# Key stage unrolled with sums spread over two pairs and one maximum a pair; query division five slots later

**Profile.** The page is one execution under the profiler, slowest core; times in us unless marked ns, Lnnn a source line. Parts: engine busy times, 40 slices in busy tenths (PEclk is TensorE's granted clock), DMA queues, the critical chain, the costliest instruction groups (busy, mean ns, idle before and its releaser), DMA issues. The chain is left out here.

```text
span 1660.2 us, 25112 instructions
## 1 busy us (share of the span) xinstructions
PE 1386.4 (84%) x8834; PEld 1301.0 (78%) x8834; DVE 806.6 (49%) x1494; ACT 629.0 (38%) x1280; POOL 585.4 (35%) x402
## 2 busy tenths in 40 slices
PE   4799985898548886798888549899999999999994
PEld 4699984787536665797777449799999999999994
DVE  7670005666349994323665335523224455555551
ACT  2211115566239873113665412321113444444440
POOL 2147775566250000501111000011610566666653
PEclk9799995787669997898989769999999999999997
DMA  5254233112410002001224352110222777778764
GB/s 168 92 200 143 48 88 87 32 37 71 190 33 0 1 1 103 9 0 47 74 70 104 83 164 59 65 59 20 69 81 108 242 239 241 238 237 237 236 169 76
DMA packets 58866, 175.27 MB, mean 106 GB/s; under 512 B 27701, under 2 KB 34539, under 8 KB 49578
## 3 DMA queue, kind: packets, MB, share of 16 engines
q1 hardware_dynamic: 44231, 135.54, 24.8%
q0 software_dynamic: 14560, 38.69, 10.2%
HBM read 128.44 MB, written 45.57 MB: 105 GB/s over the span
## 5 line engine op out<-in xcount | busy, mean ns | idle before, releaser
L103 PE MATMUL bank<-room 128*128 128x256 f32 (+2 forms) x1092 | 316.4, 290 | 33.0 <-DVE mix_lo L1726 27.6
L104 PE MATMUL bank<-att_lo,room 128*128 128x256 f32 (+1 forms) x972 | 274.3, 282 | 0.0
L103 PEld LDWEIGHTS bank<-room 128*128 128x128 f32 (+1 forms) x1092 | 207.8, 190 | 34.1 <-DVE mix_lo L1726 28.3
L117 POOL DMA_INDIRECT edges<-set_pair,set_row x160 | 202.5, 1266 | 57.5 <-issue 45.5
L104 PEld LDWEIGHTS bank<-att_lo,room 128*128 128x128 f32 x972 | 185.0, 190 | 0.0
L1973 POOL TENSOR_TENSOR lo_d<-raw_d,room 128x2304 fp32r<-128x2304 f32 x19 | 109.8, 5781 | 164.5 <-ACT room L2124 164.5
L105 PE MATMUL bank<-room,lo_g 128*128 128x256 f32 (+1 forms) x486 | 137.6, 283 | 0.0
L105 PE MATMUL bank<-room,lo_u 128*128 128x256 f32 (+1 forms) x486 | 136.6, 281 | 0.0
L103 PE MATMUL bank<-room,unit_h_hi 128*128 128x384 f32 (+1 forms) x324 | 115.6, 357 | 13.2 <-POOL lo_d L1973 8.1
L104 PE MATMUL bank<-lo_d,unit_h_hi 128*128 128x384 f32 (+1 forms) x324 | 110.9, 342 | 0.0
L105 PE MATMUL bank<-room,unit_h_lo 128*128 128x384 f32 (+1 forms) x324 | 110.9, 342 | 0.0
(11 more groups left out here) (315 smaller groups left out, 3676.1 us busy)
## 6 DMA issues: line engine op xcount, KB each, us to landing
raw_d<-in_experts SPq DMA_DIRECT2D x19, 1152.0 KB
staging<-in_experts SPq DMA_DIRECT2D x19, 1152.0 KB, 6.6
raw_u<-in_experts SPq DMA_DIRECT2D x19, 1152.0 KB, 6.8
xn<-room SPq DMA_DIRECT2D x2, 3750.0 KB, 14.8
qk<-stage SPq DMA_DIRECT2D x4, 1875.0 KB
room<-xn POOLq DMA_DIRECT2D x2, 3750.0 KB, 17.0
staging<-in_w_pieces SPq DMA_DIRECT2D x6, 1152.0 KB, 13.1
att_raw<-o_f SPq DMA_DIRECT2D x30, 128.9 KB
```

The source lines that it names most:

```text
L103: pe.matmul(out, a_hi, b_hi, start=(k == 0), stop=False)
L104: pe.matmul(out, a_hi, b_lo, start=False, stop=False)
L117: pool.indirect_dma_start(m["edges"], bass.IndirectOffsetOnAxis(ap=row[:, u:u + 1], axis=0), pair[:, u, :], None).then_inc(m["scattered"][ ...
```

**Timings so far.**

- median of three runs: 1663.0 us (1660.28 to 1663.36)
- the profiled execution's own time: 1661.94 us
- its span: 1660.2 us, mean granted clock 0.904
- TensorE busy: 1386.4 us (84%)
- VectorE busy: 806.6 us (49%)
- ScalarE busy: 629.0 us (38%)
- GpSimd busy: 585.4 us (35%)

**Task.**

```python
xn = layernorm(x)
dash = d**-0.25 * data @ proj.T                  # data is q or k
diag = 0.5 * d**-0.5 * sum(data * data)
k_prime = ratio * (exp(dash - diag - max over all) + EPS)
q_prime = ratio * (exp(dash - diag - max of the row) + EPS)
context = k_prime.T @ v                          # and k_sum, the same with v = 1
out = (q_prime @ context) / (q_prime @ k_sum)
x = x + graph(xn) + out @ w_proj.T + b_proj      # then experts
```

**Change tried.** In keys the loop over pairs is written out; the projection comes transposed and paired from the host in one transfer, and its scaling is folded into the splits; one maximum is taken over both heads of a row, so one activation of 512 makes both exponentials; the square of k moves from GpSimd to ScalarE and the weighing of v from GpSimd to VectorE; the diagonal is one product a tile; the sums of a pair follow its features by 15 slots, two blocks a slot, each head in a bank of its own together with its plain sum; each head's sums are scaled as they are read. Edge columns: 84 in the norm stage, 76 in keys, none in adjacency. In queries the diagonal is spread over five slots, GpSimd loads and squares at other slots, and product and split of the division have lags 22 and 26 instead of 17 and 21.

```diff
-SENT_FIRST = [16] * 5 + [8]
-SENT_STEP = 9
-SENT_LAST = [9, 9]
+SENT_FIRST = [16] * 5 + [4]
+SENT = SENT_FIRST + [13] * 5 + [11]
@@ adjacency, gpsimd
-            for n in range(len(SENT_FIRST) + HP, len(sent)):
-                send_edges(pool, m, sum(sent[0:n]), sent[n], n % 2, n + 1, at[n % 2])
@@ keys
+    SUM_LAG = 15
+    HALF = NT // 2
+    PLAIN = [range(0, 4), range(4, 7), range(7, NT)]
...
+            for hp in range(HP):
+                n = len(SENT_FIRST) + hp
+                send_edges(pool, m, sum(SENT[0:n]), SENT[n], n % 2, n + 1, 16 * sum(SENT[n % 2:n:2]))
...
+            def square(hp):
+                if hp >= 2:
+                    act.wait_ge(diag_done, hp - 1)
+                act.activation(k_sq[hp % 2][:], k_in, ACT.Square).then_inc(k_sq_r, 1)
...
+            def exponential(g):
+                act.wait_ge(maxed, g + 1)
+                act.wait_ge(e_lo_r, g + 1)
+                act.activation(e_f[g % 4][:].rearrange("p j f -> p (j f)"), banks[g % 4][0:TP, :], ACT.Exp,
+                               bias=neg_max[g // NT % 2][:, g % NT:g % NT + 1]).then_inc(exped, 1)
...
+            def weigh(hp):
+                dve.wait_ge(weight_r, hp + 1)
+                dve.wait_ge(v_loaded[hp % 2], 32 * (hp // 2 + 1))
+                if hp:
+                    dve.wait_ge(v_lo_r, hp)
+                dve.tensor_tensor(v_w[:], v_in[hp % 2][:], weight[hp % 2][:].unsqueeze(3)
+                                  .broadcast_to([TP, NT, 2, DV]), ALU.mult).then_inc(v_w_r, 1)
...
+            for g in range(TILES):
+                hp, i = g // NT, g % NT
+                maximum(g)
+                if hp >= 1 and i == 1:
+                    pair_top(hp - 1)
+                if g >= 2:
+                    e_low(g - 2)
+                if hp >= 1 and i == 0:
+                    pair_maximum(hp - 1)
+                if hp >= 1 and i == 2:
+                    weigh(hp - 1)
+                if hp >= 1 and i == 4:
+                    value_lows(hp - 1)
+                if hp + 1 < HP and i == 8:
+                    low(hp + 1)
+                if i == NT - 1:
+                    shift_by_diagonal(hp)
+                    own_top(hp)
...
+            for g in range(TILES):
+                hp, i = g // NT, g % NT
+                if i == 0:
+                    pe.wait_ge(k_lo_r, hp + 1)
+                pe.wait_ge(exped, g + 1)
+                features(pe, m, banks[g % 4], k_hi[hp % 2], k_lo[hp % 2], i).then_inc(product, 1)
+                diagonal(hp, i)
+                if hp >= 1 and i % HALF >= 2:
+                    plain_sums(2 * (hp - 1) + i // HALF, PLAIN[i % HALF - 2])
+                if g >= SUM_LAG:
+                    sum_heads(g - SUM_LAG)
+                if hp >= 1 and i == 0:
+                    turn_top(hp - 1)
+                if hp >= 1 and i == 1:
+                    spread_top(hp - 1)
@@ queries
-    E_LAG, T_LAG, HI_LAG, LO_LAG, O_LAG, D_LAG, N_LAG = 1, 2, 3, 4, 5, 15, 21
+    E_LAG, T_LAG, HI_LAG, LO_LAG, O_LAG, D_LAG, M_LAG, N_LAG = 1, 2, 3, 4, 5, 15, 22, 26
...
-                if live(s, D_LAG + 2) and (s - D_LAG - 2) % NT == 0:
-                    n = (s - D_LAG - 2) // NT
+                if live(s, M_LAG) and (s - M_LAG) % NT == 0:
+                    n = (s - M_LAG) // NT
                     pool.wait_ge(parts_in, 64 * (n + 1))
...
-                if live(s) and s % NT == 8 and s // NT + 1 < HP:
-                    diagonal(s // NT + 1)
+                if live(s) and 4 <= s % NT <= 8 and s // NT + 1 < HP:
+                    diagonal(s // NT + 1, [2 * (s % NT - 4), 2 * (s % NT - 4) + 1])
```

More of the change, by code:

```diff
@@ L675, in _ @@
                       allow_small_or_imprecise_dtypes=True).then_inc(consts, 1)
-            sent = SENT_FIRST + [SENT_STEP] * HP + SENT_LAST
-            at = [16 * sum(SENT_FIRST[v::2]) + 16 * SENT_STEP * (HP // 2) for v in range(2)]
-            for n in range(len(SENT_FIRST) + HP, len(sent)):
-                send_edges(pool, m, sum(sent[0:n]), sent[n], n % 2, n + 1, at[n % 2])
-                at[n % 2] += 16 * sent[n]
             for v in range(2):
-                pool.wait_ge(m["scattered"][v], at[v])
+                pool.wait_ge(m["scattered"][v], 16 * sum(SENT[v::2]))
             pool.sem_inc(all_sent, 1)
@@ L937, in keys @@
         k_lo = [room[:, 2 * EW + (2 + i) * T:2 * EW + (3 + i) * T] for i in range(2)]
-        k_sq = keep("k_sq", [P, T], F32, ctx)
+        k_sq = [keep(f"k_sq{i}", [P, T], F32, ctx) for i in range(2)]
         v_in = [keep(f"v_in{i}", [TP, NT, 2, DV], F32, ctx) for i in range(2)]
@@ L1015, in _ @@
         def _(pool):
-            pool.memset(proj_in[:], 0.0).then_inc(setup, 1)
-            pool.memset(v_in[0][:], 1.0).then_inc(setup, 1)
-            pool.memset(v_in[1][:], 1.0).then_inc(setup, 1)
             pool.memset(m["head_mask"][:], 0.0).then_inc(setup, 1)
+            for v in range(2):
+                pool.memset(v_in[v][:, :, :, D:DV], 1.0).then_inc(setup, 1)
+            pool.memset(feps[:], FEPS).then_inc(setup, 1)
             pool.wait_ge(setup, 4)
@@ L1023, in _ @@
             pool.wait_ge(setup, 6)
[L1025 to L1054, removed]
+            for hp in range(HP):
+                n = len(SENT_FIRST) + hp
+                send_edges(pool, m, sum(SENT[0:n]), SENT[n], n % 2, n + 1, 16 * sum(SENT[n % 2:n:2]))
+            pool.wait_ge(product, TILES)
+            pool.wait_ge(summed, (HP - 1) * NT)
             for h, part in enumerate((m["xn_hi"], m["xn_lo"])):
@@ L1059, in _, with high @@
         def _(act):
-            act.wait_ge(p_scaled, 1)
-            act.activation(m["proj_hi"][:], proj_in[:], ACT.Copy).then_inc(p_hi_ready, 1)
             act.sem_inc(exped, 4)
-            act.sem_inc(sums_read, 1)
-            def high(hp, v):
+            def high(hp):
                 act.wait_ge(k_loaded, 16 * (hp + 1))
-                act.activation(k_hi[v][:], k_in, ACT.Copy).then_inc(k_hi_r, 1)
-            def weights(hp, v):
-                act.wait_ge(neg_r, hp + 1)
[L1071 to L1074, removed]
+                if hp >= 2:
+                    act.wait_ge(product, (hp - 1) * NT)
+                act.activation(k_hi[hp % 2][:], k_in, ACT.Copy).then_inc(k_hi_r, 1)
@@ L1076, in values @@
             def values(hp):
                 act.wait_ge(v_w_r, hp + 1)
[L1078 to L1107, removed]
-                    if not last and i == 7:
-                        high(hp + 1, 1 - v)
-                if not first:
-                    read_sums(hp - 1)
@@ L1113, in _, with read_head @@
-            high(0, 0)
-            drive(act, step)
-            weights(HP - 1, 1)
-            values(HP - 1)
-            read_sums(HP - 1)
+                if hp >= 2:
+                    act.wait_ge(summed, (hp - 1) * NT)
+                act.activation(v_hi[hp % 2][:], v_w[:], ACT.Copy).then_inc(v_hi_r, 1)
+            def read_head(h):
+                act.wait_ge(summed, HALF * (h + 1))
+                act.activation(sums[:, h, :], banks[6 + h % 2][0:DV, 0:M + 1], ACT.Copy).then_inc(sums_read, 1)
@@ new lines, in _ @@
+            act.wait_ge(p_loaded, 16)
+            act.activation(m["proj_hi"][:], proj_in[:], ACT.Copy, scale=NORM).then_inc(p_hi_ready, 1)
+            high(0)
+            square(0)
+            for g in range(TILES):
+                hp, i = g // NT, g % NT
+                exponential(g)
+                if g:
+                    e_high(g - 1)
+                if hp >= 1 and i == 1:
+                    weights(hp - 1)
+                if hp >= 1 and i == 3:
+                    values(hp - 1)
+                if hp >= 2 and i == 0:
+                    read_head(2 * (hp - 2))
+                if hp >= 2 and i == 5:
+                    read_head(2 * (hp - 2) + 1)
+                if hp + 1 < HP and i == 7:
+                    high(hp + 1)
+                if hp + 1 < HP and i == 8:
+                    square(hp + 1)
@@ L1118, in _ @@
+            e_high(TILES - 1)
+            read_head(2 * (HP - 2))
+            weights(HP - 1)
             act.wait_ge(fin, 1)
             act.activation(factor[:], tops[:], ACT.Exp, bias=all_top[:]).then_inc(fin_act, 1)
+            values(HP - 1)
+            for h in range(2 * (HP - 2) + 1, H):
+                read_head(h)
         @block.vector
         def _(dve):
-            dve.wait_ge(p_loaded, 32)
-            dve.tensor_scalar(proj_in[:], proj_in[:], NORM, None, ALU.mult).then_inc(p_scaled, 1)
@@ L1147, in head_tops @@
                 dve.wait_ge(top_spread, hp + 1)
-                dve.tensor_copy(tops[:, bass.ds(2 * hp, 2)], spread_tops(v))
-                dve.tensor_scalar(neg_top[v][:], spread_tops(v), -1.0, None, ALU.mult).then_inc(neg_r, 1)
-            def step(hp, v, first, last):
-                for i in range(NT + 2):
-                    if i < NT:
-                        dve.wait_ge(product, hp * NT + i + 1)
-                        dve.tensor_reduce(neg_max[v][:, i, :],
```

(199 more changed lines are left out.)

135 lines of the change are left out of this document (57 added, 78 removed).

**Forecast.** Barriers end the four changed stages, so each saving reaches the end; TensorE's waits count, not its work. Norm 4, keys 25, adjacency 13 and queries 25 us make 67 us, so 1596 us, range 1570 to 1635.

**After the run.** Change in run time: -5.7%.

The changed kernel takes 1567.9 us, median of four runs (1564.4 to 1569.5), against 1663.2 us; the ratio is 0.943, 95% interval 0.9405 to 0.9447. The profiled executions have spans of 1660.2 and 1567.6 us.

| stage, us | before | after | difference | forecast |
|---|---|---|---|---|
| norm and projections | 253.4 | 250.5 | -2.9 | -4 |
| keys | 196.7 | 158.2 | -38.5 | -25 |
| adjacency | 175.3 | 155.7 | -19.6 | -13 |
| graph | 139.0 | 139.7 | +0.7 | 0 |
| queries | 207.8 | 178.1 | -29.7 | -25 |

The account below looks back on a forecast made before the run.

Parts of the forecast that it names:

- Keys: 25 us forecast: Key stage: less waiting of TensorE, a shorter head and tail, less a cost on VectorE; 25 us gained.
- a wait of 19.9 us ahead of the sums: Keys: TensorE stands still once a pair before its block of sums; this should go, 20 us.
- the low clock behind it: Keys: sums after the wait start at 0.42 us a product, later 0.28; part should go, about 5 us.
- 5 for start and end: Keys: the head loses two projection steps, 2 us; the tail part of the 5.1 us scaling wait, 3 us.
- 5 for VectorE: Keys: VectorE takes the weighing, 1.5 us a pair, and becomes nearly as full as TensorE; 5 us taken off.
- 15 slots between a tile and its sums: Keys: this distance, with the weighing moved, should remove TensorE's wait before the sums, 20 us.
- the weighing would no longer queue behind edge columns: Keys: off GpSimd the weighing escapes the edge columns' queue, helping remove TensorE's wait, 20 us.
- a stage ends with its engines: Four changed stages: a barrier ends each, so what each saves reaches the end; 67 us together.
- The way to slower: Keys: 13 columns a pair slow VectorE's splits to 2.15 us, about 33 us a pair, 1680 us; slower: 0.04.
- Adjacency: 13 us forecast: Adjacency: without 18 columns first the table loads earlier than 483.98 us; TensorE's first two groups may bound; 13 us.
- Queries: 25 us forecast: Queries: TensorE's waits of 20.7 and 9.1 us, ScalarE behind the division, mostly go at lag 26; 25 us.
- Norm: 4 us forecast: Norm stage: GpSimd's last column starts at 249.08 us, others done near 244; four columns fewer gain 4 us.

**Why the prediction was right on the side and short on the size.**

The main causes of the 95 us are four, each shown by a run. In keys there are two: the parts of the weighed v are made one tile earlier (alone on the kernel before: 13.7 us of the stage), and the squares of k and the weighing of v have left GpSimd (put back there: 20.4 us with the sums in a block, 28.2 us with the sums spread). In queries the division's product and split come five slots later (put back: 34.8 us). In adjacency no edge columns go ahead of the table (put back: 19.5 us). The stages gained 38.5, 29.7 and 19.6 us, against 25, 25 and 13 forecast; keys make up 13.5 of the 26 us that the forecast was short in the two traces.

**Keys: 25 us forecast, 38.5 measured; this term failed, in size and in its reasons.** The prediction held that TensorE's work hardly changes and only its waits do. It took away a wait of 19.9 us ahead of the sums, added 5 us for the low clock behind it, 5 for start and end, and took off 5 for VectorE. Measured: that wait fell to 8.9 us only, 11 us for 20, and TensorE's busy time for nearly the same products (948 and 942) fell by 27 us (154.3 to 127.2), as the granted clock of the stage went from 0.73 to 0.87. So the low clock is the mis-sized term, 5 against 27, and it hid that the gain on the wait was over-sized.

- That 15 slots between a tile and its sums remove the wait: refuted. With the sums back in a block the kernel took 1568.1 us, against 1567.9, and waited 6.3 us there.
- That the weighing would no longer queue behind edge columns: it never had. GpSimd was idle until the weights came in all six pairs, 21.0 us together.
- That VectorE, with the weighing added, would cost 5 us: it got 7 us less busy, since its two-input splits are no longer held by GpSimd's arithmetic (mean 0.93 and 0.86 us before, 0.69 after). With squares and weighing put back on GpSimd keys grew from 155.5 to 183.7 us, with the squares alone to 164.1 us (all three with the edge columns of before).
- What the forecast did not see: the parts of v are made one tile earlier. That alone, on the kernel before, took keys from 196.7 to 183.0 us, TensorE's wait from 19.9 to 11.7 us and its busy time from 154.3 to 145.1 us, and the kernel to 1650.4 us, 0.993 of before.

From 196.7 to 158.2 us in steps: 183.0 us with the one tile alone; 175.5 us with the whole change of keys but squares and weighing on GpSimd, 9 edge columns a pair and the sums in a block (7.5 us); 155.1 us with squares, weighing and columns as changed and the sums still in a block (20.4 us); 158.2 us with the sums spread. The last instruction of TensorE, VectorE and ScalarE ends 194.7, 180.7, 168.2, 152.8 and 152.8 us into the stage. So the step of 7.5 us is 12.5 by the engines: 3.1 at the start, up to the second pair's first product, 5.2 at the end, behind the last product of the features, and 4.2 over the pairs between. The loop written out gave 0.7 us of the stage on the kernel before, and two activations instead of one did not lengthen it in the changed kernel; the single maximum as such, the diagonal product by tile and the second buffers were not tried alone, and the 4.2 us stay open.

The forecast also took it that a stage ends with its engines. In all traces adjacency begins 22 us (21.5 to 22.4) behind GpSimd's issue of the load of `xn`. With the weighing on GpSimd that load stands behind the last weighing; in the changed kernel it stands behind the last edge column, and 5.4 us pass behind the engines where 9 columns a pair leave 2.9. This reading is from the traces; no run moved the load alone.

**The way to slower failed too.** The prediction's strongest case for a loss, 1680 us, put one split of VectorE that took 2.15 us down to GpSimd's edge columns, and feared that 13 columns a pair would stretch all splits so. (Its sum also takes 3 us for start and end of keys where the forecast took 5.) That split, at 355.08 us, lies beside the squares of k on GpSimd, 354.19 to 356.69 us. With 76 columns in keys instead of 54 the split stays at 0.69 us, and what the columns cost there, 2 to 3 us, lies behind the engines' end. The Trainium skill, SBUF — State Buffer (section "Who interferes with whom"), says that a VectorE instruction with two SBUF inputs contends with a GpSimd instruction that reads SBUF, that the port pair they share is an exclusive lock, and that a reduction never contends. The trace agrees: a split beside the weighing took 1.92 us and ended 0.55 us behind it, a reduction beside it took 0.69 us.

**Adjacency: 13 us forecast, 19.6 measured.** The forecast took the distance from VectorE's being ready (468.3 us) to the start of the table's load (484.0), about 16 us, and took some off in case TensorE's first groups of products bound. Two things were mis-sized. Those groups did not bound: TensorE was idle for 5.7 us ahead of the table's first product, waiting for VectorE. And the load and what decodes it, 3.4 us from 484.0 to the first product at 487.4, went out of the path with it: the first product comes 18.6 us earlier in the stage (18.7 us into it instead of 37.3). With the edge columns put back adjacency took 175.2 us again (175.3 before, 155.7 changed), and the kernel 19 us more.

**Queries: 25 us forecast, 29.7 measured; the mechanism held.** The prediction said that TensorE waits because ScalarE stands behind the division, and that later lags free it. ScalarE stood behind the division (43.3 us in six waits before, 16.8 us in one after, at the very end). With the old lags alone put back the stage took 212.9 us. Of TensorE's waits for VectorE in this stage, one kind fell from 20.7 to 0.8 us and the other from 12.5 to 7.8 (its longest from 9.1 to 1.4); a wait for ScalarE grew from 0.8 to 6.1 us. TensorE's busy time fell from 144.2 to 134.6 us, at a granted clock of 0.88 instead of 0.82; the forecast had no term for that.

**Norm: 4 us forecast, 2.9 measured.** Four columns fewer let GpSimd end 6 us earlier, but 6.6 us pass between its last column and the next stage, 3.2 before; what fills the rest was not settled.

**What to carry to other kernels.**

A wait of TensorE is worth more than its length: behind it the same products run at the low clock for a while (0.42 us each here, 0.28 later in the same block), and 8 us less of waiting took 9 us off TensorE's busy time as well. So price a wait by the busy time of the stretch too, against the same products at full clock. Moving arithmetic to an idle GpSimd is not free while VectorE runs instructions with two SBUF inputs; look for the stretched instruction and the row of GpSimd beside it before naming the cause. Look also at what lies between a stage's last instruction and the next stage: a transfer issued late can take back what the engines gained. When a wait ends in a chain through several engines, first look at where each link stands in its engine's order: one tile earlier was worth 14 us without any new buffer.

**What the runs showed of the hardware.**

GpSimd's indirect edge transfers, 101 us of them in keys, left VectorE's splits at 0.69 us; 30 us of its arithmetic there stretched the same splits to 0.93 and 0.86 us. With squares and weighing on GpSimd, the sums spread over ten tiles were 14 us slower than in one block (1619.9 against 1606.1 us); with them off it they were equal (1567.9 and 1568.1 us). The split that makes the low parts of v took 2.07 us with the spread and 1.53 in the block, and TensorE waited 14.1 against 8.4 us for it; whether that is the whole reason was not tested.
